# Graph attention with layer norm: own work tables for the first two pairs, x of the first pair in halves, warm-up matmuls, biases turned by TensorE

### What does this kernel compute?

```python
q = heads(x @ Wq + bq); k = heads(x @ Wk + bk); v = heads(x @ Wv + bv)
scores = einsum('bhqd,bhkd->bhqk', q, k) / sqrt(64)
probs = softmax(scores + where(adj, 0, -9e15)[:, None])
ctx = einsum('bhqk,bhkd->bhqd', probs, v)           # back to [b, s, 384]
out = layernorm(x + ctx @ Wf + bf)                  # no scale, no shift
```

### What does the change do?

- x of pair 0 is loaded in two halves, each with its own semaphore. TensorE does ten matmuls of ident (WARM) ahead of them, and turns the first half as soon as it is there.
- The biases q, k, v are loaded as nine rows of 128, from ScalarE's queue, and turned into columns by one transpose. Before, they were three loads of single elements on SyncE's queue.
- The high part of WQ is made by VectorE, not ScalarE. WF is split in unit 4 of turn 0. The load of WF goes behind the copies of chunks 0 and 1.
- SyncE copies chunk 0 of pair 0 ahead of the load of x of pair 1, chunk 1 behind it, and chunk 2 at the head of turn 0.
- The prologue ends with v of tile 0; the rest of pair 0 and x of pair 1 are in WORK_FIRST, and WORK_SECOND is the table of turn 1.
- q takes its products in the order high·high, low·high, high·low and waits for xt_high chunk by chunk.
- The class Pair loses its loop variable, which was always 0, and `hold` becomes `wait`.

```diff
+    WORK_FIRST = [
+        ([("q", 0, 2, 0)], [("k", 0, 2, 1)], [("v", 0, 1, 0)]),
+        ([("v", 0, 2, 1), ("v", 0, 3, 0), ("x", 1, 0, 1), ("x", 1, 1, 0)], [], [("x", 1, 2, 1)]),
+        ([("q", 1, 0, 0)], [("k", 1, 0, 1)], []),
+        ([("q", 1, 1, 0)], [("k", 1, 1, 1)], []),
+        ([("q", 1, 2, 0)], [("k", 1, 2, 1)], [("v", 1, 0, 0)]),
+        ([("v", 1, 1, 1)], [("v", 1, 2, 0)], []),
+    ]
+    WORK_SECOND = [
+        ([("v", 0, 3, 1), ("x", 1, 0, 0), ("x", 1, 1, 1)], [], [("x", 1, 2, 0)]),
+        ([("q", 1, 0, 1)], [("k", 1, 0, 0)], []),
+        ([("q", 1, 1, 1)], [("k", 1, 1, 0)], []),
+        ([("v", 1, 0, 1)], [("v", 1, 1, 0)], []),
+        ([("q", 1, 2, 1)], [("k", 1, 2, 0)], [("v", 1, 2, 1)]),
+        ([("v", 1, 3, 0), ("x", 2, 0, 1), ("x", 2, 1, 0)], [], [("x", 2, 2, 1), ("o", -1, 0, 0)]),
+    ]
...
-    FIRST = [("x", 0, 0, 5), ("x", 0, 1, 6), ("x", 0, 2, 7),
-             ("q", 0, 0, 0), ("k", 0, 0, 1), ("q", 0, 1, 2), ("k", 0, 1, 3),
-             ("v", 0, 0, 4), ("v", 0, 1, 0), ("v", 0, 2, 1), ("v", 0, 3, 2),
-             ("q", 0, 2, 3), ("k", 0, 2, 4),
-             ("x", 1, 0, 0), ("x", 1, 1, 1), ("x", 1, 2, 0)]
+    FIRST = [("x", 0, 5), ("x", 1, 6), ("x", 2, 7), ("q", 0, 0), ("k", 0, 1), ("q", 1, 2), ("k", 1, 0), ("v", 0, 1)]
+    FIRST_X = FIRST[:C]
+    WARM = 10
...
         def _(sp):
...
             def turn(i):
+                if i.n == 0:
+                    stack_heads(i, 2)
...
-            load_x(Pair(0, 0))
+            for n in range(2):
+                half = slice(n * QT, (n + 1) * QT)
+                sp.dma_start(x_raw[:, 0, half], x_rows[0][:, half]).then_inc(first_x_loaded[n], 16)
             sp.dma_start(w_raw[WK], weights[WK]).then_inc(w_loaded[WK], 16)
-            for column, bias in ((bq_col, bq), (bk_col, bk), (bv_col, bv)):
-                sp.dma_start(column[:], bias.rearrange("(c p) -> p c", p=P),
-                             allow_slow_non_contiguous=True).then_inc(bias_loaded, 16)
+            sp.dma_start(w_raw[WV], weights[WV]).then_inc(w_loaded[WV], 16)
+            load_adj(Pair(0))
             sp.dma_start(bf_row[:], bf.partition_broadcast(P)).then_inc(bias_loaded, 16)
-            sp.dma_start(w_raw[WV], weights[WV]).then_inc(w_loaded[WV], 16)
-            load_adj(Pair(0, 0))
-            load_x(Pair(0, 1))
+            stack_heads(Pair(0), 0)
+            load_x(Pair(1))
+            stack_heads(Pair(0), 1)
+            sp.wait_ge(w_ready[WK], 1)
             sp.dma_start(w_raw[WF], weights[WF]).then_inc(w_loaded[WF], 16)
-            for c in range(C):
-                stack_heads(Pair(0, 0), c)
-            for n in range(4):
-                sp.wait_ge(w_ready[n], 1)
-            turns(sp, turn)
+            sp.wait_ge(w_ready[WV], 1)
+            turns(turn)
...
         def _(act):
...
+            for n, bias in enumerate((bq, bk, bv)):
+                act.dma_start(bias_rows[n * C:(n + 1) * C], bias.rearrange("(c p) -> c p", p=P)).then_inc(
+                    bias_rows_loaded, 16)
+            for kind, n, bank in FIRST_X:
+                take(kind, Pair(0), n, bank)
             split_weight(WK)
             split_weight(WV)
+            act.wait_ge(bias_cols_ready, 1)
+            for kind, n, bank in FIRST[C:]:
+                take(kind, Pair(0), n, bank)
+            turns(turn)
...
         def _(dve):
...
+            split_high(WQ)
+            split_low(WQ)
+            for kind, n, bank in FIRST_X:
+                take(kind, Pair(0), n, bank)
+            dve.wait_ge(bias_turned, 1)
+            nc.vector.tensor_copy(bias_cols[:], turned_bank[1][:, 0:3 * C]).then_inc(bias_cols_ready, 1)
+            split_low(WK)
+            dve.wait_ge(bias_cols_ready, 1)
+            for kind, n, bank in FIRST[C:]:
+                take(kind, Pair(0), n, bank)
+            turns(turn)
...
         def _(pe):
...
+            for _ in range(WARM):
+                nc.tensor.matmul(turned_bank[0][:, 0:P], ident[:], ident[:], start=True, stop=True)
+            for t in range(T):
+                if t % QT == 0:
+                    pe.wait_ge(first_x_loaded[t // QT], 16)
+                for kind, n, bank in FIRST_X:
+                    mm = nc.tensor.transpose(proj_bank[bank][:, t * P:(t + 1) * P],
+                                             x_raw[:, 0, t, n * P:(n + 1) * P], ident[:])
+                    if t == T - 1:
+                        mm.then_inc(x_turned, 1)
+            pe.wait_ge(bias_rows_loaded, 48)
+            nc.tensor.transpose(turned_bank[1][:, 0:3 * C], bias_rows[:], ident[0:3 * C, 0:3 * C]).then_inc(
+                bias_turned, 1)
+            make_next((kind, Pair(0), n, bank) for kind, n, bank in FIRST[C:])
+            turns(turn)
```

More of the change, by code:

```diff
@@ L32, with __init__ @@
 class Pair:
-    def __init__(self, m, off):
-        self.m, self.off, self.par = m, off, off % 2
+    def __init__(self, n):
+        self.n, self.par = n, n % 2
     def plus(self, d):
-        return Pair(self.m, self.off + d)
-    def number(self):
-        return self.m * 2 + self.off
+        return Pair(self.n + d)
     def count(self, per, k):
-        return self.m * (2 * per) + (self.off * per + k)
+        return self.n * per + k
     def dma(self):
-        return self.m * 16 + (self.off // 2 * 16 + 16)
+        return self.n // 2 * 16 + 16
 def wait(eng, sem, value):
[L55 to L64, removed]
+    if value > 0:
         eng.wait_ge(sem, value)
@@ L113, in graph_attention, with turns @@
     ]
-    FIRST = [("x", 0, 0, 5), ("x", 0, 1, 6), ("x", 0, 2, 7),
[4 rows of a table removed]
+    FIRST = [("x", 0, 5), ("x", 1, 6), ("x", 2, 7), ("q", 0, 0), ("k", 0, 1), ("q", 1, 2), ("k", 1, 0), ("v", 0, 1)]
+    FIRST_X = FIRST[:C]
     LAST_BANKS = (0, 5, 6, 7)
+    WARM = 10
     def work(i, u, at):
[L125 to L128, removed]
+        special = {0: WORK_FIRST, 1: WORK_SECOND, PAIRS - 2: WORK_BEFORE_LAST, PAIRS - 1: WORK_LAST}
+        for kind, ahead, n, bank in special.get(i.n, WORK)[u][at]:
             j = i.plus(ahead)
-            if not isinstance(i.m, int) or 0 <= j.off < PAIRS:
+            if 0 <= j.n < PAIRS:
                 yield kind, j, n, bank
-    def turns(eng, turn):
-        for p in range(PAIRS):
-            turn(Pair(0, p))
+    def turns(turn):
+        for n in range(PAIRS):
+            turn(Pair(n))
     with ExitStack() as ctx:
@@ L149, in graph_attention @@
         neg_half = sb("neg_half", [P, T], F32)
-        bq_col = sb("bq_col", [P, C], F32)
-        bk_col = sb("bk_col", [P, C], F32)
-        bv_col = sb("bv_col", [P, C], F32)
+        bias_rows = sb("bias_rows", [3 * C, P], F32)
+        bias_cols = sb("bias_cols", [P, 3 * C], F32)
+        bq_col, bk_col, bv_col = (bias_cols[:, n * C:(n + 1) * C] for n in range(3))
         bf_row = sb("bf_row", [P, D], F32)
@@ L191, in graph_attention @@
         proj_bank = [psum(f"proj_bank{n}") for n in range(2)] + [ctx_bank] + turned_bank + score_bank
+        first_x_loaded = [sem(f"first_x_loaded{n}") for n in range(2)]
         x_loaded = [sem(f"x_loaded{n}") for n in range(2)]
@@ L203, in graph_attention @@
         const_ready = sem("const_ready")
-        w_high_ready = sem("w_high_ready")
+        bias_turned = sem("bias_turned")
+        bias_cols_ready = sem("bias_cols_ready")
+        w_high_ready = [sem(f"w_high_ready{n}") for n in range(4)]
         w_ready = [sem(f"w_ready{n}") for n in range(4)]
@@ L258, in residual @@
         def residual(j, t):
-            if isinstance(j.m, int) and j.off >= PAIRS - 2:
+            if j.n >= PAIRS - 2:
                 return x_raw[:, j.par, t]
@@ L303, in store @@
             def store(j):
-                hold(sp, normed, j.count(T, T))
-                sp.dma_start(out_rows[j.number()], y_sb[:, j.par]).then_inc(out_stored[j.par], 16)
+                wait(sp, normed, j.count(T, T))
+                sp.dma_start(out_rows[j.n], y_sb[:, j.par]).then_inc(out_stored[j.par], 16)
             def turn(i):
-                peeled = isinstance(i.m, int)
-                if not peeled or i.off + 2 < PAIRS:
+                if i.n == 0:
+                    stack_heads(i, 2)
@@ L311, in turn @@
+                if i.n + 2 < PAIRS:
                     load_x(i.plus(2))
-                if not peeled or i.off + 1 < PAIRS:
+                if i.n + 1 < PAIRS:
                     load_adj(i.plus(1))
-                follows, ends = peeled and i.off == 0, peeled and i.off == PAIRS - 1
-                if not ends:
                     stack_heads(i.plus(1), 0)
-                    if not follows:
+                    if i.n >= 1:
                         load_resid(i.plus(-1))
                     stack_heads(i.plus(1), 1)
-                if not peeled or i.off >= 2:
+                if i.n >= 2:
@@ L362, in scale_probs @@
             def scale_probs(i, u):
-                hold(pool, inv_ready, i.count(UNITS, u + 1))
+                wait(pool, inv_ready, i.count(UNITS, u + 1))
```

(133 more changed lines are left out.)

67 lines of the change are left out of this document (25 added, 42 removed).

### What did one profiled run look like?

One profiled execution on the slowest core, in us unless ns is written; L12 is line 12 of the kernel. 1 busy time (PEld: TensorE's weight loads), 2 busy tenths in 40 slices (PEclk: granted clock), 3 DMA queues, 4 the chain that ended last, 5 costly groups with the idle time before them and its releaser, 6 DMA issues.

```text
span 727.6 us, 13262 instructions
## 1 busy us (share of the span) xinstructions
PE 703.4 (97%) x4512; PEld 610.6 (84%) x4512; DVE 389.6 (54%) x1316; ACT 445.5 (61%) x1222; POOL 290.4 (40%) x522
## 2 busy tenths in 40 slices
PE   5879999999999999999999999999999999999995
PEld 4768788888888888889888888888888888888884
DVE  3243445565554664556465555655555465546576
ACT  3445776666665757566665656656566575656661
POOL 1222334343534434343443533435253434434662
PEclk9989999999999999999999999999999999999999
DMA  7784775767477656757766576666747766666402
GB/s 234 174 212 100 171 185 138 166 176 188 121 188 176 183 135 168 184 131 190 172 171 176 141 186 160 181 147 175 189 106 202 174 164 171 152 140 151 131 33 99
DMA packets 66515, 117.20 MB, mean 161 GB/s; under 512 B 16656, under 2 KB 41872, under 8 KB 66448
## 3 DMA queue, kind: packets, MB, share of 16 engines
q1 hardware_dynamic: 66048, 115.77, 63.3%
q10 hardware_dynamic: 400, 0.59, 0.2%
HBM read 28.25 MB, written 12.58 MB: 56 GB/s over the span
## 4 chain that ended last, share of the span: by engine, by line
PE 91%; ACT 3%; DVE 2%; DMA 2%; SPq 1%; POOL 1%; issue 1%; POOLq 0%; DVEq 0%
PE proj_bank L697 51%; PE score_bank L715 12%; PE ctx_bank L745 12%; PE turned_bank L728 11%; PE proj_bank L757 3%; ACT probs L440 1%; DMA x_raw<-in_x_dram 1%; PE turned_bank L697 1%; DMA adj_raw<-in_adj_dram 1%; DVE stats L626 1%; PE score_bank L855 0%; POOL probs L368 0%; ACT w_high L432 0%; SPq L300 0%; POOL w_low L373 0%
## 5 line engine op out<-in xcount | busy, mean ns | idle before, releaser
L368 POOL TENSOR_SCALAR probs<-probs,inv_col 128x256 f32<-128x256 f32 x384 | 183.7, 498 | 380.6 <-DVE inv_col L572 380.4
L440 ACT ACTIVATE probs<-probs,low_col 128x256 f32<-128x256 f32 x384 | 192.3, 502 | 123.3 <-DVE low_col L564 123.3
L564 DVE CUSTOM_DVE_ANT_0 probs<-score_bank,mask 128x256 f32<-128x256 f32 x384 | 139.4, 420 | 36.0 <-PE score_bank L715 36.0
L715 PEld LDWEIGHTS score_bank<-qk_stack 128*128 128x128 f32 x768 | 101.3, 189 | 12.4 <-issue 12.1
L715 PE MATMUL score_bank<-qk_stack 128*128 128x256 f32 x768 | 110.4, 286 | 0.0
L449 ACT COPY probs_t<-turned_bank 128x512 f32<-128x512 f32 x192 | 101.4, 578 | 5.1 <-PE turned_bank L728 5.1
L728 PE MATMUL turned_bank<-ident,probs 128*128 128x128 f32 x768 | 101.7, 276 | 2.6 <-POOL probs L368 2.5
L728 PEld LDWEIGHTS turned_bank<-ident,probs 128*128 128x128 f32 x768 | 90.4, 142 | 10.5 <-POOL probs L368 3.7
L745 PE MATMUL ctx_bank<-probs_t,v_sb 128*64 128x256 f32 x760 | 92.6, 385 | 0.0
L697 PE MATMUL proj_bank<-xt_high,w_high 128*128 128x512 f32 x276 | 84.5, 415 | 2.9 <-DVE xt_low L603 1.2
L576 DVE SCALAR_TENSOR_TENSOR ctx_low<-ctx_bank,bv_col,ctx_high 128x512 fp32r<-128x512 f32 x47 | 35.3, 751 | 88.1 <-ACT ctx_high L453 88.1
(11 more groups left out here) (100 smaller groups left out, 992.3 us busy)
## 6 DMA issues: line engine op xcount, KB each, us to landing
qk_stack<-qk_flat SPq DMA_DIRECT2D x96, 384.0 KB, 4.0
qk_stack<-qk_flat SPq DMA_DIRECT2D x288, 128.0 KB, 3.8
x_raw<-in_x_dram SPq DMA_DIRECT2D x16, 768.0 KB, 5.1
out_dram<-y_sb SPq DMA_DIRECT2D x15, 768.0 KB, 3.6
resid<-in_x_dram SPq DMA_DIRECT2D x14, 768.0 KB, 5.1
adj_raw<-in_adj_dram SPq DMA_DIRECT2D x16, 128.0 KB, 4.9
out_dram<-y_sb SPq DMA_DIRECT2D x4, 192.0 KB, 2.0
y_sb<-in_L_gnn_Wq_dram ACTq DMA_DIRECT2D x1, 576.0 KB, 6.3
```

Source lines behind the costliest of these rows:

```text
L368: nc.gpsimd.tensor_scalar(tile, tile, inv_col[:, at:at + 1], 1.0, ALU.mult, ALU.mult).then_inc(scaled, 1)
L440: nc.scalar.activation(tile, tile, ACT.Exp, bias=low_col[:, at:at + 1], scale=-1.0, accum_out=sum_col[:, at:at + 1]).then_inc(exp_done, 1)
L564: nc.vector.tensor_tensor_reduce(out=probs[:, u % 2, k], in0=score_bank[(2 * u + h) % 3][:, q * S:(q + 1) * S], in1=mask[:, i.par, (u % 2) ...
L715: mm = nc.tensor.matmul(banks[h][:, q * S:(q + 1) * S], qk_stack[:, c, h, 0, rows], qk_stack[:, c, h, part, keys], start=part == 1, stop=p ...
```

### How long did it take before?

| what | value |
|---|---|
| median time | 728.45 us |
| profiled execution: time / span | 729.37 / 727.6 us |
| PE busy | 703.4 us (97%) |
| PEld busy | 610.6 us (84%) |
| ACT busy | 445.5 us (61%) |
| DVE busy | 389.6 us (54%) |
| POOL busy | 290.4 us (40%) |
| PE busy in 0 to 20, 20 to 40, 40 to 60, 60 to 85 us | 11.93, 16.19, 16.84, 23.77 us |
| granted clock there (share of full) | 1.00, 0.95, 0.88, 1.00 |
| PE busy from 85 to 600 us | 515 of 515 us |
| PE busy from 600 to 728 us | 119.71 us |

### What was predicted before the run?

After the first turn TensorE works back to back, so only the start can move. Gains of 1.3 us at the turn of unit 1 and 1.2 us later make 2.5 us off 728.45: 726.0 us, range 721.0 to 730.5.

### What happened to the run time?

About level: a run takes 0.4% more time than it did.

The changed kernel took 731.92 us (median of 6 runs, 731.07 to 732.88) beside 728.88 us before (median of 6). The ratio is 1.004, with a 95% interval of 1.0026 to 1.0054: 3.0 us slower. The profiled execution took 732.88 us, with a span of 731.1 us; before it was 729.37 and 727.6 us. So the two traces differ by 3.5 us in the span.

A forecast was written before the change was run, and what follows sets the result against it.

The forecast's parts named there:

- the date of the gate: Turn of unit 1 at 46.4 instead of 51.79, 5.4 us earlier; less 4.1 us of work not done, 1.3 us ahead.
- the copies of chunk 2 begin: Start of the copies ahead of the adjacency load of pair 1, put near 32.5 us.
- from there to the issue of the load: Adjacency of pair 1 issued behind the eight copies of chunk 2, as before, from 37.49 to 44.88.
- from issue to landing: Adjacency load of pair 1 to take 5.12 us as before, landing near 44.7.
- the low clock: Behind the new wait for the stacked heads, at the first scores: about 1.5 us of low clock.
- The other term of the sum: Later tables may close the last small gap at 75 to 80 us, worth 1.2 us.
- The front: Start of the kernel: x in halves, warm-up matmuls and WQ split end k of chunk 0 about 2.9 us earlier, at 13.8.
- The wait for the stacked heads: Ahead of the first scores: heads of chunk 0 land near 24.5, TensorE has work until 19.5, about 5 us of new wait.
- the low clock at the gate: Behind the gap at the turn of unit 1 the low clock stays; eight turns took 2.03 us where later 1.03.
- the prediction's way to the other side: Heads land 2 us later, adjacency 2 us later again: 2.5 us ahead becomes 1.5 us behind, ending at 730 us.
- The earlier start: In the start, where TensorE idles 7.0 us for x and 3.3 us for xt_low, k of chunk 0 ends about 2.9 us earlier.

The follow-up runs named there:

- the front of the change: Kernel before with x halves, ten warm-up matmuls, biases as rows, new splits, loads and q-product order; tables, prologue, copies as before: 731.01 us, ratio 1.0016.

### Why was the prediction wrong?

**Main cause.** The changed kernel is 3.0 us slower because TensorE waits in both kernels for the same event, and in the changed one it has done less by then. This gate is the turn of unit 1 of pair 0 (the transposition of its probabilities): it needs probabilities that GpSimd scales only behind the mask of pair 1, and that mask needs the adjacency of pair 1, a load which SyncE issues behind the copies of chunk 2 of q and k. The load landed at 50.01 us before and at 49.80 after, so the gate opened at the same time (51.79 and 51.58). But the new tables put k of chunk 0 and q of chunk 1 of pair 1 behind it: 18 matmuls, 4.1 us, that the old kernel had done by then. With those two pieces alone moved back ahead of the gate, the changed kernel took 726.74 instead of 731.92 us. With the load alone issued in the prologue it took 723.23 us, and the wait of 7.1 us was gone. (The kernel before took 728.88 us beside the changed kernel, 730.29 and 729.89 us beside these two runs.) The sum for the two traces: 4.1 us of work missing less 0.2 us of an earlier gate makes 3.9 us, and the span is 3.5 us longer, so 0.4 us was won back behind the gate. There the changed kernel has a wait of 0.8 us at 82 us, and the kernel before was idle for 1.2 us between 78 and 80 us.

**The step that failed** is the date of the gate. The prediction saw the gate and the work that is missing ahead of it: the turn of unit 1 was to come at 46.4 instead of 51.79, 5.4 us earlier, less 4.1 us of work not yet done, so 1.3 us ahead. The turn came at 51.58, 0.2 us earlier, and the same sum gives 3.9 us behind. The adjacency landed at 49.80 instead of near 44.7, 5.1 us off, in these terms:

| term | predicted | measured |
|---|---|---|
| the copies of chunk 2 begin | 32.5 | 34.18 |
| from there to the issue of the load | 7.39 (as before) | 7.85 |
| from issue to landing | 5.12 (as before) | 7.78 |

The differences add up to 4.8 us; the predicted terms add up to 45.0 and not to 44.7, which is the rest. The landing is the largest, 2.7 us. It was taken over from a place where the DMA engines had been half idle: from 30 to 40 us their mean busy share was 0.52 in the kernel before and 1.05 in the changed one. This is the line of the kernel before:

```profile
30.00:40.00 10.00, 6.70 (x39) 5.95 (x38) 4.44 (x9) 5.21 (x12) 1.86 (x4) 0.90 0.52 113
```

and these are two of the changed kernel:

```profile
20.00:30.00 10.00, 5.59 (x17) 4.82 (x18) 1.47 (x8) 1.58 (x6) 0.00 (x0) 0.69 1.01 226
30.00:40.00 10.00, 9.87 (x60) 9.06 (x60) 3.73 (x12) 5.46 (x14) 1.86 (x4) 0.97 1.05 205
```

(the columns are the stretch and its length, the busy time of PE, PEld, DVE, ACT and POOL with their counts, the granted clock, the DMA share, which can read a little over 1, and GB/s). Loads that had been over by then, x of pair 1 and WF, now stood among the copies in the 20 us ahead of the adjacency, and the x of pair 2 issued just ahead of it took 8.0 us to land where it took 5.0. With the copies of chunk 2 begun 1.5 us later (46 needless matmuls in the start) the load took 4.86 us. The traces of all eight kernels fall into two groups by the DMA share from 35 to 40 us:

| kernel | DMA share, 35 to 40 us | x of pair 2, to landing | adjacency of pair 1, if issued behind it |
|---|---|---|---|
| before | 0.29 | 5.0 us | 5.1 us |
| before, with the front of the change | 0.30 | 4.8 us | 5.3 us |
| before, with the early load | 0.17 | 4.9 us | |
| changed, with 46 needless matmuls | 0.77 | 5.0 us | 4.9 us |
| changed | 1.07 | 8.0 us | 7.8 us |
| changed, with two pieces moved ahead | 1.10 | 7.4 us | 7.3 us |
| changed, with v moved ahead | 1.08 | 7.4 us | 7.2 us |
| changed, with the early load | 1.08 | 7.9 us | |

That the backlog is the reason is argued from these figures; no run isolated it. The Trainium skill, on the page "DMA: Bandwidth & Descriptors", section "Queues, rings and completion order", says that each DMA engine takes the descriptors of an issuer's ring in order; the trace agrees so far as both loads got slower together, by 3.0 and 2.7 us.

The start of the copies, 1.7 us late, is mostly the low clock. The prediction gave it 1.5 us behind the wait for the heads. The eight matmuls of the first scores took 2.08 for 1.19 us, and the 18 of q and k of chunk 2 took 6.10 us (26.49 to 32.59), where the same 18, at the full clock in the run with that wait filled by v, took 4.12: about 2.9 us together, 1.4 us more than predicted. In the stretch from 25 to 30 us the granted clock was 0.50, the lower of its two levels.

**The other term of the sum,** 1.2 us for a small gap at 75 to 80 us that the later tables might close, came to 0.4 us: the gap closed, and the new wait of 0.8 us at 82 us took its place.

**What was right.** The front: k of chunk 0 was to end at 13.8 and ended at 13.17. The wait for the stacked heads: they were to land near 24.5 and landed at 24.37, and about 5 us of wait were 5.6. That the low clock at the gate would stay: eight turns took 2.02 us as before. And the way in which it could go wrong: a later landing of the adjacency turned the sign, as the prediction's way to the other side had it. It had put that at 2 us for the heads and 2 us more for the load; the heads came in time, and the load alone was off by 5 us. It named the right event, then, but not what delayed it.

**What was right as a mechanism but not worth what it seemed.** The earlier start counted as a gain to be carried to the gate. The kernel before with the front of the change alone took 731.01 us, ratio to before 1.0016 (0.9998 to 1.0035): 3.6 us won at k of chunk 0 were lost again to a wait of 2.7 us for the heads and the low clock behind it, and the adjacency was issued at 45.13 instead of 44.88. And in the changed kernel, filling the wait for the heads with v of three tiles changed a median of 731.92 to 731.77 us: the wait at the gate grew from 7.1 to 9.7 us.

**What the rest of the change is worth.** With the load of the adjacency issued early in both, the changed kernel took 723.23 us (ratio 0.9914, 0.9895 to 0.9932) and the old one 724.98 us (0.9929, 0.9908 to 0.9949). So the new start is probably worth 1 to 2 us once the gate is out of the way; the intervals overlap, and it stays open how much.

### What carries over to other kernels?

When work is moved between a prologue and its first turns, find the one event that both versions wait for last, date it in the new order from the state that the queues will be in, and then count the needed work that stands ahead of it: that count, not the idle time ahead, is what the move is worth. A small load whose buffer is free has no business behind large copies in an issuer's program order: moved ahead, the 128 KB of adjacency were worth 5.3 us in the old kernel (724.98 us, with 730.29 us beside it) and 8.7 us in the changed one (723.23 against 731.92 us, from two sets; 9.2 us by the ratios). In these traces a landing time read behind a half-idle stretch (5.1 us) did not hold behind a busy one (7.2 to 7.8 us). Another way to open the gate, GpSimd scaling unit 1 ahead of the mask of pair 1, was not tried.

### What was not expected of the hardware?

- A plain float32 matmul of 128x128 by 128x128 is recorded as two instructions: the ten warm-up matmuls are x20 and took 4.64 us in the slow start, 46 are x92 and took 10.27 us at the full clock, 0.22 us each. A float32 transpose of the same size is one record, and eight take 0.87 us, 0.11 us each. Whoever fills a gap with plain matmuls needs half as many as the time of a transpose suggests.
- The clock behind a wait is not told by the wait's length alone. Behind waits of 2.54, 4.17, 7.11 and 9.70 us for scaled probabilities eight turns took 2.02 or 2.03 us; behind one of 1.99 us four took 0.66 us, the full clock. But behind one of 3.79 us, in the kernel before with the front of the change, the first four still took 0.66 us and the next four 0.99. And behind the same wait of 3.3 us for xt_low, four transposes took 1.11 us in the kernel before, 0.80 in that kernel with the load early, and 0.66 in that kernel with the front of the change alone. In the turns that took 2.02 us the granted clock was 0.50, the level of 1.2 GHz, and in the four that took 0.66 us it was 1.00, that of 2.4 GHz.
- The granted clock of the profile says nothing of the first microseconds: in all six kernels with warm-up matmuls it stood at 1.00 while these took 0.39 to 0.46 us each, and 46 more of the same at about 19 to 29 us took 0.22 us each.
